# Cross-attention and experts on one core: projection steps taken two pairs of heads at a time

**Profiler page.** How to read it: one execution, slowest core, us unless ns; L and a number is a source line. 1 busy time by engine, 2 the same in 40 slices (tenths; PEclk the granted TensorE clock), 3 DMA queues, 4 the chain that set the end, 5 groups by cost and what they waited for, 6 DMA issues and landing times.

```text
span 1662.5 us, 24355 instructions
## 1 busy us (share of the span) xinstructions
PE 1520.5 (91%) x8493; PEld 1212.8 (73%) x8493; DVE 938.1 (56%) x2187; ACT 761.9 (46%) x1887; POOL 679.8 (41%) x568
## 2 busy tenths in 40 slices
PE   6899999899999999999999999999999577777776
PEld 5677777688888888888888889888988433333332
DVE  2565655566666676666776666766666422223322
ACT  1333333666666666666666666666664011111111
POOL 1000000565555565565655655655653112222222
PEclk8999999999999999999999999999999687888888
DMA  7544454213111121121121211211201568888885
GB/s 246 191 166 143 162 178 176 107 62 96 48 57 64 47 79 63 47 80 41 55 86 47 70 58 41 81 60 48 76 21 40 183 217 263 287 284 286 291 286 116
DMA packets 64678, 205.74 MB, mean 124 GB/s; under 512 B 6762, under 2 KB 28548, under 8 KB 57412
## 3 DMA queue, kind: packets, MB, share of 16 engines
q1 hardware_dynamic: 54686, 184.92, 32.9%
q0 software_dynamic: 7264, 18.09, 4.9%
q10 hardware_dynamic: 2630, 1.43, 0.3%
HBM read 150.52 MB, written 53.90 MB: 123 GB/s over the span
## 4 chain that ended last, share of the span: by engine, by line
PE 72%; DMA 18%; DVE 4%; ACT 2%; issue 2%; POOL 0%; POOLq 0%; SPq 0%; ACTq 0%; DVEq 0%
PE bank L1284 56%; DMA out_rows<-ysum,si 15%; PE bank L1230 8%; DMA f_q<-in_wquery 2%; PE bank L1145 2%; PE bank L1276 1%; ACT prob L778 1%; DMA xg<-n_rows,gi 1%; PE bank L1383 1%; DVE negmax L903 1%; DVE probTl L913 1%; PE bank L1209 1%; PE bank L1200 1%; PE bank L1189 1%; DVE ctxTl L918 0%
## 5 line engine op out<-in xcount | busy, mean ns | idle before, releaser
L778 ACT ACTIVATE prob<-bank,negmax 128x375 f32<-128x375 f32 x448 | 259.4, 579 | 358.9 <-DVE negmax L903 357.0
L699 POOL TENSOR_TENSOR prob<-prob,rinv 128x1500 f32<-128x1500 f32 x112 | 301.0, 2688 | 265.9 <-DVE rinv L908 265.9
L903 DVE TENSOR_REDUCE negmax<-bank 128x1 f32<-128x375 f32 x448 | 243.5, 544 | 160.4 <-PE bank L1284 149.3
L913 DVE TENSOR_TENSOR probTl<-bank,probTh 125x512 fp32r<-125x512 f32 x336 | 220.4, 684 | 13.3 <-ACT probTh L785 9.9
L706 POOL TENSOR_TENSOR qpTl<-qpf,qpTh 128x512 fp32r<-128x512 f32 (+1 forms) x128 | 145.9, 1145 | 154.6 <-ACT qpTh L807 154.6
L785 ACT CAST probTh<-bank 125x512 fp32r<-125x512 f32 x336 | 185.9, 591 | 0.5 <-PE bank L1230 0.5
L1284 PE MATMUL bank<-w_oh,ctxTh 128*128 128x512 f32 x448 | 178.9, 399 | 2.7 <-DVE ctxTl L918 2.7
L1284 PE MATMUL bank<-w_ol,ctxTh 128*128 128x512 f32 x448 | 178.0, 397 | 0.0
L1284 PE MATMUL bank<-w_oh,ctxTl 128*128 128x512 f32 x448 | 176.6, 394 | 0.0
L1230 PEld LDWEIGHTS bank<-ident,prob 128*125 128x125 f32 x1344 | 163.9, 187 | 10.2 <-POOL prob L699 0.7
L1230 PE MATMUL bank<-ident,prob 128*125 128x128 f32 x1344 | 165.0, 273 | 0.4 <-POOL prob L699 0.4
(11 more groups left out here) (150 smaller groups left out, 2861.5 us busy)
## 6 DMA issues: line engine op xcount, KB each, us to landing
w13s<-in_w SPq DMA_DIRECT2D x32, 1536.0 KB, 8.3
qp_rows<-qst SPq DMA_DIRECT2D x32, 896.0 KB, 4.1
qpf<-qp_rows SPq DMA_DIRECT2D x32, 896.0 KB, 5.0
w2s<-in_w SPq DMA_DIRECT2D x32, 768.0 KB, 10.7
f_q<-in_wquery SPq DMA_DIRECT2D x16, 544.0 KB, 4.4
n_rows<-n2w SPq DMA_DIRECT2D x28, 288.0 KB, 2.1
xs<-in_x SPq DMA_DIRECT2D x32, 224.0 KB, 4.3
x<-in_x SPq DMA_DIRECT2D x28, 256.0 KB, 2.6
```

Of the source, the lines that this page charges most:

```text
L699: nc.gpsimd.tensor_tensor(prob[n % 2][:, :, :], prob[n % 2][:, :, :], rinv[:, n % 2, :].rearrange("s (h l) -> s h l", l=1).broadcast_to([P ...
L778: nc.scalar.activation(prob[n % 2][:, j, :], banks[bank][:, 0:L], ACT.Exp, bias=negmax[:, n % 2, j:j + 1], accum_out=rsum[:, n % 2, j:j + ...
L903: nc.vector.tensor_reduce(negmax[:, n % 2, j:j + 1], banks[bank][:, 0:L], AX.X, ALU.max, negate=True).then_inc(max_done, 1)
L913: nc.vector.tensor_tensor(probTl[:, j, :], banks[bank][0:LP, :], probTh[:, j, :].bitcast(F32), ALU.subtract).then_inc(free[bank], 1)
```

**Starting point.**

| what | value |
|---|---|
| time, median of 3 runs | 1655.22 us (1654.65 to 1666.45) |
| profiled execution, own time | 1664.29 us |
| its span in the profile | 1662.5 us |
| PE busy over the span | 1520.5 us (91%) |
| DVE, ACT, POOL busy | 938.1, 761.9, 679.8 us |
| 140 to 160 us (projection): PE busy, granted clock | 20.00 of 20.00 us, 1.00 |
| same stretch: DVE, ACT, POOL busy | 13.19, 7.99, 1.64 us |

**Reference program.**

```python
# x (32, 112, 512), ctx_512 (32, 375, 128); 16 heads, K = 128, DC = 128, CQ = 384, R = 64
q_hk  = (layernorm(x) @ Wq.T).reshape(b, s, H, K)
q_big = einsum('bshk,hkq->bshq', q_hk, w_kc_q)
q_r   = einsum('bshq,hqr->bhsr', q_big, W_qr)           # R = 64 values for each head
kv    = kv_c * cos + rotate_half(kv_c) * sin
k_r   = einsum('bld,hdr->bhlr', kv, W_kr)
attn  = softmax(einsum('bhsr,bhlr->bhsl', q_r, k_r))
x     = x + (einsum('bhsl,bld->bhsd', attn, kv) through w_kc_kv and Wo)
x     = x + experts(layernorm(x))                        # 64 experts, the best 8 for each token
```

**Patch.** Large products are taken two pairs at a time, and small products follow for two pairs; the split intermediate `qrh`, `qrl` gets four buffers for each part instead of two. Their allocation moves behind the release of the folding stage's buffers. All other steps keep their places in the list.

```diff
@@ project_steps
     for m in range(2 * HP):
         k, n = divmod(m, HP)
         more = not (last and k)
-        s.append(("qr", m))
+        if m % 2 == 0:
+            s += [("qr", m), ("qr", m + 1)]
         if more and n in (0, 2, 3, 5):
             s.append(("ln1a", (k, (0, 2, 3, 5).index(n))))
         if m or not first:
@@ buffers
-        qrh = [qm(f"qrh{i}", [P, PT], F32R) for i in range(2)]
-        qrl = [qm(f"qrl{i}", [P, PT], F32R) for i in range(2)]
...
         fold.close()
+        qrh = [qm(f"qrh{i}", [P, PT], F32R) for i in range(4)]
+        qrl = [qm(f"qrl{i}", [P, PT], F32R) for i in range(4)]
@@ ScalarE, VectorE, TensorE: n % 2 becomes n % 4
-                    nc.scalar.copy(qrh[n % 2][:, :], banks[bank][:, 0:PT]).then_inc(qr_upper, 1)
+                    nc.scalar.copy(qrh[n % 4][:, :], banks[bank][:, 0:PT]).then_inc(qr_upper, 1)
...
-                    nc.vector.tensor_tensor(qrl[n % 2][:, :], banks[bank][:, 0:PT], qrh[n % 2][:, :].bitcast(F32),
+                    nc.vector.tensor_tensor(qrl[n % 4][:, :], banks[bank][:, 0:PT], qrh[n % 4][:, :].bitcast(F32),
...
-                        split(banks[bank][:, 0:PT], [(wkrh[h, w, :], wkrl[h, w, :], qrh[n % 2][h, :], qrl[n % 2][h, :])]
+                        split(banks[bank][:, 0:PT], [(wkrh[h, w, :], wkrl[h, w, :], qrh[n % 4][h, :], qrl[n % 4][h, :])]
```

**Forecast.** The prediction took the projection to be bound by TensorE. From 1655 us, -7 for seams, +31 for normed rows and +5 for the lower part gave about 1683 us; it predicted 1682 us, range 1666 to 1692.

**Effect.** Slower: a run takes 2.6% more time than it did.

The changed kernel takes 1699.2 us (median of 6 runs, 1696.54 to 1702.85) against 1654.93 us before: ratio 1.0256, 95% interval 1.0228 to 1.0283. It is slower by 44 us. The forecast was 1682 us, with a range that ended at 1692.

What follows compares the result with a forecast made beforehand.

Steps and rivals of the forecast that it cites:

- The waits for normed rows: TensorE, at transpositions in the first two groups of a transposing half-region: waits 2.2 us for normed rows, 14 times, 31 us.
- The wait for the lower part of the normed tokens: TensorE, before the next half's large product, with one small product after the last transposition: 0.7 us, seven times, 5 us.
- The seams: Projection, between full-height and 64-row matmuls: two pairs share two seams, 0.4 us less; 18 of 32 groups gain, 7 us.
- "I expect short waits not to change" the clock: TensorE's clock in the projection: granted in full throughout, short waits expected not to change it; no term in the sum.
- The other outcome that the forecast named: VectorE: statistics run ahead of the second split's wait, normed rows arrive in time, only seams count: 1648 us; no own chance.

**Why the prediction was right in direction and too low.**

The forecast was 1682 us, in a range of 1666 to 1692, and the changed kernel took 1699.2 us against 1654.93 before. The main cause is shown: one shared list orders the steps of all engines, and putting two large products ahead of the layer norm's step also put the norm behind the second product's split on VectorE. TensorE then waits for normed rows 14 times, 31.5 us in all, and after 9 of these waits it runs for some steps at a lower clock, which costs another 13.6 us. With the norm alone moved back between the two splits the kernel took 1654.81 us against 1658.19 for the kernel before, ratio 0.998: the whole loss of 2.56% is gone. With the norm alone made late in the kernel before, the loss appears in the old order of products too: ratio 1.0374.

- **The waits for normed rows, forecast as 14 of 2.2 us, 31 us: right.** The trace has 14, 12 of them of about 2.15 us, and the intervals ahead of the transpositions grew by 31.5 us. The statistics started when VectorE was done with the second split, not earlier, though their input was there: the load of these rows had been issued at 136.45, and no load of such rows took more than 6.4 us to land. The Trainium skill, "TensorE: Matmul & The Clock Gate", section "Architectural detail: the array is 16× 32×32, not 1× 128×128", says that ScalarE and VectorE take their queues strictly in order. The trace agrees: statistics at 150.43, right behind a split that began at 149.89.
- **The wait for the lower part of the normed tokens, forecast as seven of 0.7 us, 5 us: right.** Behind the last transposition of each half of the list there is now only one small product before the next large product, which needs that lower part. Seven intervals of 0.93 us stand in place of 0.30, 4.4 us.
- **The seams, forecast as 7 us saved: right.** A seam is a change between full-height and 64-row matmuls, and two pairs taken together share two of them. The kernel with the norm back in time, at a clock of 1.00, spends 229.8 us in the projection (70.29 to 300.10) against 231.2. It still has the 4.4 us, and about 0.8 us more at the start of the attention loop (1.07 us in place of 0.30 between its last small product and the first scores); without them it is 6.6 us shorter.
- **"I expect short waits not to change" the clock: wrong, and the step that failed.** The forecast saw a granted clock of 1.00 before, took it to hold, and so put the clock at nothing in its sum. In the changed kernel it was 0.94 over the projection; behind 9 of the 14 waits large matmuls started 0.37 us apart in place of 0.20. With the same waits filled by ten useless matmuls each, the clock stayed at 1.00, and the projection took 261.1 us in place of 274.6. So the idle time lowered the clock, at a price of 13.6 us. That kernel took 1685.72 us against 1658.19, 27.5 us more than before; the forecast's terms without the clock, -7 + 31 + 5, add to 29. (From 1655 us they give 1684, which the forecast put at about 1683 and then at 1682; with 13.6 for the clock they give 1698.) The Trainium skill, same page, section "What's actually happening", says that the array's clock is gated to half by default and that activity releases the gate; the trace agrees on the two levels, with a granted clock of 0.50 from 163 to 165 us and 1.00 before the change, and the steps of 0.37 and 0.20 us for the same matmul, 1.8 to 1, come near that ratio.
- **The other outcome that the forecast named, normed rows in time and 1648 us: did not happen in this kernel.** It needed the statistics ahead of the second split. The kernel that puts them there had no such wait and ended at 0.998 of before (0.9951 to 1.001).

The parts make up the growth of the projection: 31.5 + 4.4 + 13.6 + 0.7 - 6.8 = 43.4 us. The 0.7 us stand at the start of the attention loop, which the forecast left out. The 6.8 for the seams is not measured by itself here: it is what is left of the 43.4 us. The kernel with the norm back in time gives 6.6 for it.

**What to carry to other kernels.**

When steps of several engines come from one list, moving a step for one engine moves it on the others as well: for each engine, look at what now stands ahead of the step that the critical engine will need next. A wait on TensorE may have two prices, the wait and slower matmuls behind it: here 31.5 and 13.6 us for 14 waits. A clock of 1.00 before a change, in a stage without such waits, did not carry over to the same stage with them. Useless matmuls in the wait tell the two prices apart; putting the step back where it was removed both.

**What the runs showed of the hardware.**

Idle times of about 2.15 us (12 of the 14; the other two were 2.4 and 2.8 us) on a TensorE that was otherwise busy lowered its granted clock after 9 of 14. In the kernel with the norm made late in the old order of products, where 13 of them were about 2.75 us and one 3.2, it fell after all 14, with a mean of 0.91 over the projection in place of 1.00. The length of a wait alone does not decide it: the two longest of the changed kernel were not followed by a fall. What does decide was not tried. The fall did not always begin with the first matmul behind the wait: after the wait that ended at 116.5 us the first four steps between large matmuls behind the transposition still took 0.28 us and three times 0.20, as they do in stretches at 1.00, and steps of 0.37 us followed only then. The seven waits that lengthened a seam from 0.30 to 0.93 us were followed by no slow steps.
